# Expert numbers packed seven to an integer in the slot loop of a GNN and mixture-of-experts kernel

## What was changed

The expert numbers (0 to 7, three bits) are combined on VectorE, seven to a number, in place of the cast to `tile_expert`. Each engine loads eight such integers at the start of the last stage, and takes a slot's number out with a shift and a mask when it comes to the slot. The two waits for the last scatter-adds stand in SyncE's program and not in GpSimd's. The wait for both halves of the last slot's gelu results stands before the fifth of its eight pairs of second products; the first four wait for the first half alone (a wait that `down` has at hc == 0).

```diff
--- before.py
+++ after.py
@@ -874,7 +874,9 @@
         logits = sb("logits", [P, NT, NX], F32)
         slot_read = sb("slot_read", [P, ST], F32)
         slot_add = sb("slot_add", [P, ST], F32)
-        tile_expert = sb("tile_expert", [P, ST], I32)
+        PACK, BITS = 7, 3
+        assert ST % PACK == 0 and NX == 1 << BITS and BITS * PACK <= 24
+        packed = sb("packed", [P, ST // PACK], I32)
         b2_loaded = sem("b2_loaded")
         with ExitStack() as s4:
 
@@ -912,7 +914,7 @@
             place_k = x_in_f[:, FREE + 5 * LN:FREE + 7 * LN].rearrange("p (k t e) -> p k t e", k=2, e=NX)
             row_hot, slot_hot = arr("row_hot", [2, TG, P], F16), arr("slot_hot", [2, TG, 2, ST], F16)
             used, token = arr("used", [ST]), arr("token", [ST])
-            unused = arr("unused", [ST])
+            unused, packed_f = arr("unused", [ST]), arr("packed_f", [ST // PACK])
 
             p_turn = [ps(f"p_turn4{k}", s4) for k in range(2)]
             p_logit = [ps(f"p_logit{k}", s4) for k in range(2)]
@@ -1177,7 +1179,11 @@
                                               iota_slot[:].unsqueeze(2).to_broadcast([P, ST, NX]), ALU.is_le))
                     link(dve, V.tensor_reduce(expert_f[:], ended[:], AX.X, ALU.add))
                     link(dve, V.tensor_scalar(expert_c[:], expert_f[:], float(NX - 1), None, ALU.min))
-                    V.tensor_copy(tile_expert[:], expert_c[:])
+                    digits = expert_c[:].rearrange("p (g k) -> p g k", k=PACK)
+                    link(dve, V.tensor_copy(packed_f[:], digits[:, :, PACK - 1]))
+                    for k in range(PACK - 2, -1, -1):
+                        link(dve, V.scalar_tensor_tensor(packed_f[:], packed_f[:], float(NX), digits[:, :, k], ALU.mult, ALU.add))
+                    V.tensor_copy(packed[:], packed_f[:])
                     dve.wait_ge(hots_used, 2 * NG)
                     link(dve, V.tensor_copy(used[:], p_slot[:, 0:ST]))
                     link(dve, V.scalar_tensor_tensor(token[:], used[:], HALF_N, p_slot[:, ST:2 * ST], ALU.mult, ALU.add))
@@ -1188,7 +1194,6 @@
 
         with ExitStack() as s5:
             HALF = HC // 2
-            SU = 28
             rows = sb("rows", [P, 2, D + NX], F32, s5)
             b2_rows = sb("b2_rows", [P, NX, D], F32, s5)
             gate_now = sb("gate_now", [P, 4], F32, s5)
@@ -1217,24 +1222,25 @@
             w1h_f, w1l_f = (w[:].rearrange("p a h -> p (a h)") for w in (w1h, w1l))
             w2_f = w2[:].rearrange("p a q i d -> p (a q i d)")
 
-            def experts_of(engine, lo, n):
+            def packs_of(engine):
                 return nc.values_load_multi_w_load_instructions(
-                    tile_expert[0:1, ds(lo, n)], engines=(engine,), min_val=0, max_val=NX - 1,
-                    skip_runtime_bounds_check_because="clamped on chip")[1]
+                    packed[0:1, 0:ST // PACK], engines=(engine,), min_val=0, max_val=(1 << (BITS * PACK)) - 1,
+                    skip_runtime_bounds_check_because="digits clamped on chip")[1]
+
+            def expert_at(engine, packs, t):
+                if not 0 <= t < ST:
+                    return None
+                return engine.snap((packs[t // PACK] >> (BITS * (t % PACK))) & (NX - 1), min_val=0, max_val=NX - 1)
 
             def exists(s):
                 return not isinstance(s, int) or 0 <= s < ST
-
-            def slot_experts(engine, s, before, after):
-
-                first, end = s - before, s + SU + after
-                lo, hi = max(first, 0), min(end, ST)
-                return [None] * (lo - first) + list(experts_of(engine, lo, hi - lo)) + [None] * (end - hi)
 
             with nc.Block() as block:
                 @block.sync
                 def _(sp):
                     sp.dma_start(b2_rows[:], a["L0_ffn_b2"].partition_broadcast(P)).then_inc(b2_loaded, 16)
+                    sp.wait_ge(y_added[0], 16 * (ST // 2))
+                    sp.wait_ge(y_added[1], 16 * (ST // 2))
 
                 @block.gpsimd
                 def _(pool):
@@ -1269,8 +1275,6 @@
                         add_out(s - 2, s // 2 - 1, s % 2)
                     add_out(ST - 2, (ST - 2) // 2, (ST - 2) % 2)
                     add_out(ST - 1, (ST - 1) // 2, (ST - 1) % 2)
-                    pool.wait_ge(y_added[0], 16 * (ST // 2))
-                    pool.wait_ge(y_added[1], 16 * (ST // 2))
 
                 @block.scalar
                 def _(act):
@@ -1309,10 +1313,9 @@
                     set_read(0, 0, 0)
                     set_read(1, 0, 1)
                     x_hi(0, 0)
+                    packs = packs_of(ENG.Activation)
                     for s in range(ST):
-                        if s % SU == 0:
-                            experts = slot_experts(ENG.Activation, s, 0, 0)
-                        tick(s, s // 2, s % 2, experts[s % SU])
+                        tick(s, s // 2, s % 2, expert_at(act, packs, s))
                     set_add(ST - 2, (ST - 2) // 2, (ST - 2) % 2)
                     set_add(ST - 1, (ST - 1) // 2, (ST - 1) % 2)
 
@@ -1363,14 +1366,16 @@
                                 down(s - 1, 1 - par, before, hc)
 
                     turn(0, 0, 0)
+                    packs = packs_of(ENG.PE)
+                    before = None
                     for s in range(ST):
-                        if s % SU == 0:
-                            experts = slot_experts(ENG.PE, s, 1, 0)
-                        tick(s, s // 2, s % 2, experts[s % SU], experts[s % SU + 1])
-                    last = experts_of(ENG.PE, ST - 1, 1)
-                    pe.wait_ge(h_ready, 2 * ST)
+                        expert = expert_at(pe, packs, s)
+                        tick(s, s // 2, s % 2, before, expert)
+                        before = expert
                     for hc in range(HC):
-                        down(ST - 1, (ST - 1) % 2, last[0], hc)
+                        if hc == HALF:
+                            pe.wait_ge(h_ready, 2 * ST)
+                        down(ST - 1, (ST - 1) % 2, before, hc)
 
                 @block.vector
                 def _(dve):
@@ -1419,15 +1424,15 @@
                         weigh(s - 1, half - 1 + par, 1 - par, before)
                         hidden_lo(s, par, 1)
 
-                    first = experts_of(ENG.DVE, 0, 1)
-                    apply_ln(0, 0, first[0])
+                    packs = packs_of(ENG.DVE)
+                    before, expert = None, expert_at(dve, packs, 0)
+                    apply_ln(0, 0, expert)
                     x_lo(0, 0)
                     for s in range(ST):
-                        if s % SU == 0:
-                            experts = slot_experts(ENG.DVE, s, 1, 1)
-                        tick(s, s // 2, s % 2, experts[s % SU], experts[s % SU + 1], experts[s % SU + 2])
-                    last = experts_of(ENG.DVE, ST - 1, 1)
-                    weigh(ST - 1, (ST - 1) // 2, (ST - 1) % 2, last[0])
+                        after = expert_at(dve, packs, s + 1)
+                        tick(s, s // 2, s % 2, before, expert, after)
+                        before, expert = expert, after
+                    weigh(ST - 1, (ST - 1) // 2, (ST - 1) % 2, before)
 
 def kernel(**inputs):
     import numpy as np
```

## The program it belongs to

```python
logits = xt @ Wr + br                      # xt: layernormed x, 3125 x 256
top_p, top_idx = jax.lax.top_k(softmax(logits), 2)
weights = top_p / top_p.sum(axis=-1, keepdims=True)
xe = xn[None] * ln_g[:, None, :] + ln_b[:, None, :]              # xn: layernorm of xt
h = gelu(einsum('end,edh->enh', xe, W1) + b1[:, None, :])        # D = 256, H = 1024
y = einsum('enh,ehd->end', h, W2) + b2[:, None, :]
out = (weights[:, :, None] * y[of the two experts]).sum(axis=1)
```

## The kernel as it stood

| | |
|---|---|
| time, median of 3 runs | 1085.95 us (1085.07 to 1086.53) |
| profiled execution: own time | 1088.94 us |
| profiled execution: span | 1087.2 us |
| mean granted TensorE clock, share of full speed | 0.841 |
| PE busy (matmul) | 839.4 us, 77% |
| DVE / ACT / POOL busy | 710.5 (65%) / 391.8 (36%) / 529.5 (49%) us |
| last stage: first turn of rows on PE to the end | 741.2 to 1087.2 us |
| PE idle there before L1338 with no releaser shown | 6.8 us, once |

### Profiler output for the unedited kernel

How to read it: one execution, slowest core, us unless ns; L and a number is a source line. 1 busy time by engine, 2 the same in 40 slices (tenths; PEclk the granted TensorE clock), 3 DMA queues, 4 the chain that set the end, 5 groups by cost and what they waited for, 6 DMA issues and landing times. The chain is left out here.

```text
span 1087.2 us, 21248 instructions
## 1 busy us (share of the span) xinstructions
PE 839.4 (77%) x5567; PEld 566.6 (52%) x5567; DVE 710.5 (65%) x1867; ACT 391.8 (36%) x1074; POOL 529.5 (49%) x555
## 2 busy tenths in 40 slices
PE   4799996776677666767666754935999997999994
PEld 1344443554344333444434432924887785887782
DVE  4598765776666666667665656693666664666662
ACT  4133331112112122122210000753776674777662
POOL 1300004777777777777777773001444443444442
PEclk9899998897766778686787686556999998999997
DMA  7544444555545455555553334611332331333331
GB/s 224 179 194 184 184 189 132 145 151 143 156 143 152 146 153 146 151 152 152 147 154 108 107 107 143 222 31 59 52 52 47 51 52 31 51 51 48 50 52 21
DMA packets 71754, 128.14 MB, mean 118 GB/s; under 512 B 14182, under 2 KB 46718, under 8 KB 71518
## 3 DMA queue, kind: packets, MB, share of 16 engines
q0 software_dynamic: 29520, 66.19, 25.3%
q1 hardware_dynamic: 27454, 42.96, 11.2%
q10 hardware_dynamic: 14672, 17.63, 5.1%
HBM read 86.80 MB, written 39.94 MB: 117 GB/s over the span
## 5 line engine op out<-in xcount | busy, mean ns | idle before, releaser
L767 POOL DMA_INDIRECT gathered<-y_table,row_idx x391 | 371.1, 949 | 258.0 <-POOLq L229 139.1
L822 PE MATMUL p_sum<-gathered,hot_w 128*128 x830 | 316.7, 528 | 157.5 <-SPq L758 152.1
L822 PEld LDWEIGHTS p_sum<-gathered,hot_w 128*128 128x128 f32 x830 | 192.7, 256 | 276.1 <-issue 249.5
L846 DVE TENSOR_TENSOR acc<-p_sum,acc 128x256 f32 x415 | 175.8, 424 | 165.1 <-PE p_sum L822 160.2
L1338 PE MATMUL p_h<-xe_h,w1h 128*128 128x128 f16 x896 | 175.8, 221 | 10.7 <-issue 6.8
L1338 PE MATMUL p_h<-xe_l,w1h 128*128 128x128 f16 x896 | 175.8, 221 | 0.0
L1338 PE MATMUL p_h<-xe_h,w1l 128*128 128x128 f16 x896 | 175.7, 221 | 0.0
L1349 PE MATMUL p_y<-w,h_h 128*128 x448 | 172.3, 385 | 2.7 <-DVE h_l L1413 2.7
L1247 POOL DMA_INDIRECT rows<-xn_table,read_now x56 | 55.1, 984 | 230.7 <-DMA out<-y,add_now 103.4
L1299 ACT ACTIVATE h<-p_h,params 128x128 f32<-128x128 f32 x448 | 128.2, 369 | 98.9 <-PE p_h L1338 98.9
L832 DVE TENSOR_SCALAR hot_w<-iota_row,dst_rel,weight 128x128 f32<-128x128 f32 x415 | 152.6, 369 | 2.7 <-PEq L229 2.7
(11 more groups left out here) (236 smaller groups left out, 916.6 us busy)
## 6 DMA issues: line engine op xcount, KB each, us to landing
y_table<-ystage SPq DMA_DIRECT2D x48, 512.0 KB, 2.6
x_first<-in_L_ffn_W ACTq DMA_DIRECT2D x64, 256.0 KB, 3.1
gathered<-y_table,row_idx POOLq DMA_INDIRECT x391, 2.8
out<-acc SPq DMA_DIRECT2D x5, 640.0 KB
xn_table<-xn SPq DMA_DIRECT2D x5, 640.0 KB, 3.4
wg<-in_L_gnn_W SPq DMA_DIRECT2D x8, 256.0 KB, 6.4
x_in<-in_x SPq DMA_DIRECT2D x3, 640.0 KB, 4.5
w1h<-in_x SPq DMA_DIRECT2D x1, 1280.0 KB
```

The costliest lines, as they stand in the source:

```text
L767: pool.indirect_dma_start(out=gathered[:, (t + 1) % RING, :], out_offset=None, in_=y_table[:, :], in_offset=bass.IndirectOffsetOnAxis(ap=r ...
L822: pe.matmul(p_sum[p % SUMS][:, 0:D], hot_w[:, p % HOTS, :], gathered[:, ds(need[p % UNROLL] % RING, 1), :].rearrange("p a d -> p (a d)"), ...
L846: V.tensor_tensor(here, p_sum[p % SUMS][:, 0:D], here, ALU.add).then_inc(added, 1)
```

## Expected

TensorE was taken to set the last stage's pace: 56 slots, each a little over 5.4 us of matmuls. Terms -8.3 - 2.0 + 1.5 + 3.6 = -5.2 us gave 1080.8 us, between 1076.5 and 1087.5.

## Measured

The kernel needs nearly the same time, 0.46% less.

| | before | after |
|---|---|---|
| time, median of 5 runs | 1086.12 us (1085.07 to 1088.25) | 1081.41 us (1081.22 to 1081.79) |
| ratio, with its 95% interval | 1 | 0.9954 (0.994 to 0.9969) |
| profiled execution: own time / span | 1088.94 / 1087.2 us | 1081.41 / 1079.6 us |
| mean granted TensorE clock | 0.841 | 0.843 |

The ratio stands for 5.0 us less, between 3.4 and 6.5. One execution of each is profiled, and the one of the kernel before is 2.8 us over the median of its timed runs, so the 7.6 us is not the gain.

The account below looks back on a forecast made before the run.

Parts of the forecast that it names:

- The load at slot 28 and the slow products behind it: Last stage, slot 28: with no load inside the loop, TensorE's stop and slow products go, up to 8.3 us less.
- The gap: Slot 28, where engines load their next 28 expert numbers: TensorE stands for 5.81 us with no releaser shown.
- The slow stretch: TensorE's products after the slot 28 load, at full pace only at 915.44: 2.5 us lost, about half of 5.4 us.
- The last products: Kernel's end: eight of sixteen last second products run in idle time before the last h_l; about 2.0 us off, at most 2.7.
- Seven further VectorE operations: Ahead of slot_read, on the way into the last stage: small linked operations at 0.22 us each add 1.5 us.
- One register step of 65 ns more in each slot: TensorE's sequencer, last stage: one unhidden step in each of 55 slots, priced from VectorE's queue, adds 3.6 us.
- The move of the last waits to SyncE: Kernel's end: counted as nothing, since the end behind the last scatter looks fixed.

## Looking back

### Why the prediction was right, and where its terms were off

The forecast was 1080.8 us against the measured 1081.41, 5.2 us less against 5.0 (3.4 to 6.5). The main cause of the gain is the one that it named: the change takes out TensorE's register load in the middle of the slot loop. In the traces the slot with that load fell from 14.83 to 5.67 us. With the changed kernel's packed integers left to ScalarE and VectorE, and the loads given back to TensorE alone, the slot took 14.81 us again and the kernel 1087.3 us, where on the same chip the kernel before took 1086.47 and a packed kernel 1081.02. The time is what is left of this after the slots became a little longer. That the total came so near is in part luck: the profile's terms add up to 7.6 us and not to 5.2, with each of its four terms off by 0.5 to 0.9 us and a fifth put at nothing.

- *The load at slot 28 and the slow products behind it, forecast at 8.3 us:* it was 9.16 us by the trace. The gap was the part mis-sized. The forecast took 5.81 us, the piece that the chain of waits calls issue, but TensorE stood for 6.78 us: its products had ended at 903.25, while that piece began at 904.22. The slow stretch was half lost, as the forecast had it: between 910.03 and 915.12 the granted clock was 0.52, about the lower of TensorE's two levels (1.2 and not 2.4 GHz), and four groups of products and a turn that take 2.9 us at full clock took 5.25 us, 2.4 us more. The load took 7.1 us on TensorE, 0.24 us for each of 29 values, where 28 values at the start of the stage took 1.9 us. It does this every time: with four lots of 14 slots in place of two of 28, each of the three loads inside the loop cost 4.8 to 5.6 us, and the kernel took 6.4 us more. What makes a value nearly four times as dear inside the loop was not tried; it isn't another engine's load at the same time, since TensorE alone took 7.3 us.
- *The last products, forecast at 2.0 us, at most 2.7:* the last slot fell by 2.55 us (6.49 to 3.94), and with the two ends changed alone by as much. Of this 1.31 us is the earlier wait at an equal clock (5.25 us with packing alone, 3.94 with both). The other 1.24 us is the clock, which was granted at 0.67 during the last products in the profile of before. It was 1.00 in all five traced kernels with the earlier wait, packed or not. Of the three with the whole wait it fell in two (before, and the one with four lots of loads, 0.62) and stayed at 1.00 in the third (packing alone), with TensorE idle for 2.5 us ahead of the products in all three. So the earlier wait may have kept the clock up, but one execution of each does not show it.
- *Seven further VectorE operations, forecast at +1.5 us:* they cost 1.51 us, and the first turn of rows moved by 1.50 us. By the first mark of a slot (VectorE's y_lo) only 0.65 us was left. That part was not foreseen, and it goes with the clock: from 753 to 756 us it was granted at 0.50 to 0.75 in four of the eight traces, and there the first mark came 17.2 to 17.5 us behind the first turn; it was 1.00 in the other four, with 15.7 to 16.4 us. Packed kernels and kernels with loads are in both groups, so the 0.85 us is not shown to be the change's.
- *One register step of 65 ns more in each slot, forecast at +3.6 us:* it was +4.2 us over 52 slots, 76 to 86 ns a slot. The size came near for the wrong reason. There are two operations, each shown with 32 to 36 ns, and the next one starts some 0.1 us later (starts at 1059.4, 1059.5 and 1059.6 us). Part of that is hidden, the rest is not. That the operations in TensorE's own program cause it is shown from both sides: with the loads back on TensorE alone the slots returned to 5.58 and 5.55 us, while moving ScalarE's and VectorE's operations into their idle time left them at 5.66 us. Placing TensorE's two operations earlier in the slot, ahead of its last two groups of products, did not help either (5.67 and 5.68 us). That the sequencer has hardly any time to spare in a slot is argued from this and from the count: in the kernel before it handles some 42 register operations and waits in 5.56 us, one each 0.13 us, and two of them follow each other at 0.1 us at best. The Trainium skill ("Perfetto Trace Analysis", Sequencer-only Instruction) says that the profile shows of such an instruction only its execution, and neither the fetch, nor the wait, nor the push of a semaphore; the starts here, 0.1 us apart against 36 ns shown, agree.
- *The move of the last waits to SyncE, counted as nothing "since the end behind the last scatter looks fixed":* this step failed. The end was no fixed 6.5 us but GpSimd's drain of 6.1 us, which began only when GpSimd's own wait was over. With that wait on SyncE the drain begins while the last scatter is under way, and the span ends 4.7 us behind the landing and not 6.4 to 6.5. Of these 1.8 us about 1 is lost again, as the last scatter now waits for the one before, whose row numbers ScalarE writes behind the high half (h_h) of the last slot's gelu results. The net is 0.73 us, and 0.67 us with the two ends changed alone.

By the traces the terms add up to 7.6 us, by the timed runs to 5.0. The break at the load is not what differs from one execution to another: it was 14.79 to 14.83 us long in all three traces of a kernel with 28 slots to a load. The clock is: without the 1.24 us at the end and the 0.85 us at the start, which the profile of before lost to a lower clock and that of after did not, 5.5 us are left, an estimate inside the measured 3.4 to 6.5. How often each clock comes in an ordinary execution no run tells. The profiled executions also lie on opposite sides: before took 1088.94 us, 2.8 over the median of its runs, and packing alone 1082.74, 1.5 under its own, which is why that one shows 6.2 us by the spans and 3.3 timed.

### What to carry to other kernels

Where TensorE starts a product each 55 ns, as here, look at its sequencer as a resource of its own. The duration shown for a register operation (36 ns) is not its price, and neither is the 0.1 us between two starts, which bounds it: two operations more cost 76 to 86 ns a slot. A value loaded inside the loop cost 0.24 us. When you price a gap, take TensorE's whole idle time and not the last piece of the chain of waits, and add what the lower clock costs behind it (here 2.4 us behind 6.8). Taking values out of packed integers paid since it replaced a load in the loop, but two operations a slot gave back 4.2 of 9.2 us; whether the expert's place can be had without operations on TensorE's sequencer was not tried. At the end of a kernel, try the last DMA wait on an engine that has little to drain (SyncE's drain took 7 ns, GpSimd's 6.1 us and more), and look at what the last transfer but one waits for.

### What the runs showed of the hardware that was not expected

- On TensorE a register load of 28 values took 1.9 us at the start of the stage and one of 29 values 7.1 to 7.3 us in the middle of the loop; ScalarE's 28 values took 1.74 us even there, 3.04 us for 14 in another place.
- A register operation shown with 36 ns on TensorE's sequencer was followed by the next one after 0.1 us.
- GpSimd's drain took 6.1 us when the last scatter had landed, and 8.6 to 8.7 us when it began some 4 us ahead of the landing.
- With the same pause of 2.5 us ahead of them, the last sixteen products got a clock of 0.67 and 0.62 in two kernels and of 1.00 in a third.
